# Shared forward block common to eight tiles instead of four, loops unrolled over eight tiles, and a reordered prologue in a fused graph kernel

### Which function is being tuned?

```python
xn = layernorm(x)
# relational graph layer
xw = einsum('nd,rdh->nrh', xn, W_rel)             # 16 relations
agg = segment_sum(xw[src, edge_type], dst, 6250)  # 206250 edges
gnn = relu(agg + xn @ W_self + bias)
# mixing layer: q, k, v of xn; column-normalised k2, row-normalised q2
mix = (v + q2 @ (k2.T @ v) / sqrt(N)) @ W_out + b_out
x = x + gnn + mix
# shared MLP plus 4 gated experts (top 2) on layernorm(x)
out = x + ffn(layernorm(x))
```

### What does the change do?

The shared block is common to eight tiles (`GROUP = 8`), and the loops over tiles on GpSimd and TensorE are unrolled over eight. The prologue is changed as well. The issue of the three edge ranges and the row differences (`steps`) change places on GpSimd among the table subtractions `ln_pool`. On VectorE the window bounds come before the first statistics and the row search behind the second chunk. The spans of one tile and of each member of a group come out of matmuls with a difference matrix. The swap of the two halves of block 17 is done by TensorE while it turns the block. The source copy comes before the last normalisation, and the flag is summed before the keys are turned. `st` and `rfb` lie in the tile `u_g`.

```diff
--- before.py
+++ after.py
@@ -28,6 +28,7 @@
 SHARED = FWD - 1
+GROUP = 8
...
@@ -101,8 +104,8 @@
     return isinstance(t, int) and t == T - 1 and b >= TAIL_TB
 
 
-def shared_got(four, place):
-    return four * (16 * (4 * RB - 3)) + 16 * (RB if place < 0 else 2 * RB + (RB - 1) * place)
+def shared_got(group, place):
+    return group * (16 * (GROUP * RB - GROUP + 1)) + 16 * (RB if place < 0 else 2 * RB + (RB - 1) * place)
...
             for c in range(NC_P):
                 ln_in(c)
-                if c == 1:
+                if c == 3:
                     sp.dma_start(rows, dst.rearrange("(r c) -> r c", c=ROW)).then_inc(s["list_in"], 16)
             for c in range(NC_P - 1):
...
+            ln_pool(0)
+            pool.wait_ge(s["tail_in"], 6 * 16)
+            pool.wait_ge(s["start_ready"], 1)
+            for full, own in ((dst, dst_g), (src, src_g), (etype, typ_g)):
+                pool.indirect_dma_start(own, None, full[0:E // HALF * HALF].rearrange("(r c) -> r c", c=HALF),
+                                        bass.IndirectOffsetOnAxis(ap=ei[0:HALVES, 1:2], axis=1),
+                                        bounds_check=E - HALF, oob_is_err=False).then_inc(s["edges_got"], 16)
+            ln_pool(1)
+            ln_pool(2)
             pool.wait_ge(s["list_in"], 16)
             pool.wait_ge(s["next_in"], 16)
             pool.memset(steps[:, ROW - 1:ROW], 0).then_inc(s["order_made"], 1)
...
-            for c in range(NC_P - 1):
+            for c in range(3, NC_P - 1):
                 ln_pool(c)
...
-                with pool.Fori(0, T // 4 - 1) as k:
-                    for place in range(4):
-                        gather(4 * k + (1 + place), 1 - place % 2, own, k, place)
-                for place in range(4):
-                    gather(T - 4 + place, 1 - place % 2, own, T // 4 - 1, place)
+                with pool.Fori(0, T // GROUP - 1) as k:
+                    for place in range(GROUP):
+                        gather(GROUP * k + (1 + place), 1 - place % 2, own, k, place)
+                for place in range(GROUP):
+                    gather(T - GROUP + place, 1 - place % 2, own, T // GROUP - 1, place)
 
...
             def ln_scale(c):
                 ln_rstd(c)
+                if c < 2:
+                    dve.scalar_tensor_tensor(nbias[:, c, :], mv[:, c, :, 0], -1.0, rstd[:, c, :], ALU.mult,
+                                             ALU.mult).then_inc(s["ln_scaled"], CH)
+                    return
                 for j in range(CH):
                     dve.tensor_scalar(nbias[:, c, j:j + 1], mv[:, c, j, 0:1], rstd[:, c, j:j + 1], -1.0, ALU.mult,
...
-            ln_stats(0)
-            ln_scale(0)
-            ln_stats(1)
-            ln_scale(1)
-            ln_stats(2)
-            dve.wait_ge(s["row_got"], 16)
-            row_f = srcf_g[:, 0:ROW]
-            link(dve.tensor_scalar(row_f, row_f.bitcast(I32), anchor, None, ALU.is_lt, ALU.add,
-                                   accum_out=ec[hv, 5:6]))
-            link(dve.scalar_tensor_tensor(ec[hv, 6:7], ec[hv, 4:5], float(ROW), ec[hv, 5:6], ALU.mult, ALU.add))
-            dve.tensor_scalar(ei[hv, 1:2], ec[hv, 6:7], shift, 0.0, ALU.add, ALU.max)\
-                .then_inc(s["start_ready"], 1)
-            ln_scale(2)
-            ln_stats(3)
-            ln_scale(3)
-            ln_stats(4)
-
...
             for j, (fwd, bwd, none) in enumerate(((fwd_lo, bwd_lo, -FAR), (fwd_hi, bwd_hi, FAR))):
@@ -961,66 +954,62 @@
                 link(dve.scalar_tensor_tensor(win[hv, j, 0:BWD], win[hv, 2 + j, 0:BWD], is_bwd, fwd[:, 0:BWD],
                                               ALU.mult, ALU.add))
                 link(dve.scalar_tensor_tensor(win[hv, j, BWD:FWD], is_bwd, none, fwd[:, BWD:FWD], ALU.mult, ALU.add))
+            t8 = slice(0, T + 1 - GROUP)
+            link(dve.tensor_tensor(group_c[hv, SPAN_C:SPAN_C + T], ident[hv, T:HALVES], ident[hv, 0:T], ALU.subtract))
+            link(dve.memset(group_c[0:1, MORE_C:MORE_C + T - 1], 0.0))
+            link(dve.memset(group_c[0:1, MORE_C + T - 1:MORE_C + T], PAD_EDGES))
+            link(dve.tensor_reduce(group_c[t8, LEAD_C:LEAD_C + 1], ident[t8, 1:T + 1 - GROUP:GROUP], AX.X, ALU.add))
+            ln_stats(0)
+            ln_scale(0)
+            ln_stats(1)
+            ln_scale(1)
...
+            link(dve.tensor_scalar(ec[hv, 6:7], ec[hv, 4:5], float(ROW), ec[hv, 5:6], ALU.mult, ALU.add))
+            dve.tensor_scalar(ei[hv, 1:2], ec[hv, 6:7], shift, 0.0, ALU.add, ALU.max)\
+                .then_inc(s["start_ready"], 1)
+            ln_stats(2)
+            ln_scale(2)
+            ln_stats(3)
+            ln_scale(3)
+            ln_stats(4)
+
+            lead, edges, shares = group_c[t8, LEAD_C:LEAD_C + 1], win[t8, 2, 0:GROUP], win[t8, 2, GROUP:GROUP + 2]
+            needs = win[t8, 3, 0:2 * GROUP].rearrange("p (c k) -> p c k", c=2)
+            link(dve.memset(span, FAR))
...
+            link(dve.tensor_copy(edges, banks[7][t8, 1:2 * GROUP:2]))
+            link(dve.scalar_tensor_tensor(edges, banks[7][t8, 0:2 * GROUP:2], float(ROW), edges, ALU.mult, ALU.add))
+            in_pairs = edges.rearrange("p (k c) -> p c k", c=2)
+            link(dve.tensor_scalar(needs[:, :, 0:GROUP // 2], in_pairs, float(2 * BWD * P), None, ALU.is_gt))
+            for c in range(2):
+                link(dve.tensor_scalar(needs[:, 1 - c, GROUP // 2:GROUP], in_pairs[:, c, :], float(2 * BWD * P + P // 2), None,
+                                       ALU.is_gt))
+            link(dve.tensor_reduce(shares, needs, AX.X, ALU.add))
+            link(dve.tensor_scalar(bad[t8, 4:6], shares, 1.0, lead, ALU.is_gt, ALU.mult))
             ln_scale(5)
             ln_stats(6)
-
...
+            dve.wait_ge(s["edges_got"], 48)
+            dve.tensor_copy(srcf_g, src_g).then_inc(s["srcf_ready"], 1)
+            dve.wait_ge(s["srcf_ready"], 1)
             ln_normal(6)
             dve.wait_ge(s["places_made"], 1)
             link(dve.tensor_scalar(places[hv, :], places[hv, :], span, FAR, ALU.is_ge, ALU.mult))
 
 
...
-
-            def swap_halves(own):
-
-                left, right = own[:, BWD * P:BWD * P + P // 2], own[:, BWD * P + P // 2:HALF]
-                link(dve.tensor_tensor(swap, right, left, ALU.subtract))
-                link(dve.scalar_tensor_tensor(left, swap, turned_row, left, ALU.mult, ALU.add))
-                link(dve.scalar_tensor_tensor(right, swap, straight_row, right, ALU.mult, ALU.add))
-
-            swap_halves(srcf_g)
-            dve.nop().then_inc(s["edges_kf"], 1)
...
-            swap_halves(key_g)
             dve.nop().then_inc(s["edges_kf"], 1)
...
             dve.wait_ge(s["flag_sum"], 1)
-            link(dve.tensor_reduce(flag_f[:, :], banks[2][0:1, 0:4], AX.X, ALU.add))
+            link(dve.tensor_reduce(flag_f[:, :], banks[7][0:1, 24:30], AX.X, ALU.add))
             dve.tensor_copy(flag[:, :], flag_f[:, :]).then_inc(s["flag_ready"], 1)
...
-            fours = [slice(first, first + T - 4, 4) for first in (1, 2, 3, 4)]
-            mine, apart = gate[:, 0:T // 4], gate[:, T // 4:2 * (T // 4)]
-            for other in fours[1:]:
+            members = [slice(first, first + T - GROUP, GROUP) for first in range(1, GROUP + 1)]
+            mine, apart = gate[:, 0:T // GROUP], gate[:, T // GROUP:2 * (T // GROUP)]
+            for other in members[1:]:
                 link(dve.tensor_scalar(mine, key_t[:, other, SHARED], FAR / 2, None, ALU.is_lt))
-                link(dve.tensor_tensor(apart, idx_t[:, other, SHARED], idx_t[:, fours[0], SHARED], ALU.subtract))
+                link(dve.tensor_tensor(apart, idx_t[:, other, SHARED], idx_t[:, members[0], SHARED], ALU.subtract))
                 link(dve.tensor_tensor(apart, apart, mine, ALU.mult))
-                link(dve.tensor_tensor(idx_t[:, fours[0], SHARED], idx_t[:, fours[0], SHARED], apart, ALU.add))
+                link(dve.tensor_tensor(idx_t[:, members[0], SHARED], idx_t[:, members[0], SHARED], apart, ALU.add))
             dve.nop().then_inc(s["turned_k"], 1)
...
+            for k in range(GROUP + 1):
+                n, first = (T + 1 - GROUP, k) if k < GROUP else (T, 0)
+                own = banks[7][0:n, 2 * k:2 * k + 2]
+                mm(own, group_c[0:HALVES, SPAN_C + first:SPAN_C + first + n], ec[0:HALVES, 4:6], start=True, stop=False,
+                   skip_group_check=True)
+                last = mm(own[:, 1:2], group_c[0:1, MORE_C + first:MORE_C + first + n], ones[0:1, 0:1], start=False,
+                          stop=True, skip_group_check=True)
             last.then_inc(s["spans_ready"], 1)
 
             def turn(k, source, bank):
                 for j in range(min(4, FWD - 4 * k)):
                     b = 4 * k + j
-                    last = nc.tensor.transpose(bank[:, j * P:j * P + HALVES], source[:, b * P:(b + 1) * P],
-                                               ident[0:HALVES, 0:HALVES])
+                    own = bank[:, j * P:j * P + HALVES]
```

(111 more changed lines are left out.)

6 lines of the change are left out of this document (removed).

### What does the profiler show before the change?

One profiled execution on the slowest core, in us unless ns is written; L12 is line 12 of the kernel. 1 busy time (PEld: TensorE's weight loads), 2 busy tenths in 40 slices (PEclk: granted clock), 3 DMA queues, 4 the chain that ended last, 5 costly groups with the idle time before them and its releaser, 6 DMA issues.

```text
span 2253.8 us, 53017 instructions
## 1 busy us (share of the span) xinstructions
PE 1969.0 (87%) x18196; PEld 1624.4 (72%) x18196; DVE 1248.3 (55%) x4450; ACT 719.6 (32%) x1807; POOL 1665.5 (74%) x1754
## 2 busy tenths in 40 slices
PE   0369888888888889999999999999999999999998
PEld 0257666676666668878877787787887787787886
DVE  7666556545645655554554565465455455545544
ACT  5423222323322322332332333233233233333323
POOL 5677777777777777777777777777777777777771
PEclk9979999999989999999999999999999999999999
DMA  8655445445544544444444444444444444444441
GB/s 257 198 149 151 135 139 147 138 132 145 148 132 139 151 129 126 138 127 118 138 127 121 137 126 122 132 131 121 125 137 122 126 134 124 126 130 128 126 122 43
DMA packets 156330, 304.11 MB, mean 135 GB/s; under 512 B 37171, under 2 KB 99868, under 8 KB 155855
## 3 DMA queue, kind: packets, MB, share of 16 engines
q0 software_dynamic: 80912, 223.07, 35.2%
q1 hardware_dynamic: 73604, 78.18, 10.7%
q10 hardware_dynamic: 1630, 0.04, 0.0%
HBM read 269.34 MB, written 31.83 MB: 134 GB/s over the span
## 4 chain that ended last, share of the span: by engine, by line
PE 52%; POOL 19%; issue 10%; DVE 9%; DMA 7%; ACT 2%; DVEq 0%; POOLq 0%; SPq 0%; ACTq 0%
POOL ring L593 19%; PE bank L1497 13%; PE bank L1521 13%; PE bank L1524 6%; DMA ring<-table,idx_now 5%; PE bank L1511 3%; PE bank L1641 3%; PE bank L1544 2%; DVE hot L1123 2%; PE bank L1636 2%; PE bank L1620 1%; PE bank L1666 1%; DVE s_lo L1144 1%; PE bank L1632 1%; DMA ring<-x 1%
## 5 line engine op out<-in xcount | busy, mean ns | idle before, releaser
L593 POOL DMA_INDIRECT ring<-table,idx_now x1675 | 1614.6, 964 | 504.0 <-issue 458.0
L1497 PE MATMUL bank<-hot,ring 128*128 128x256 f16 (+10 forms) x9392 | 780.5, 237 | 135.0 <-DMA ring<-table,idx_now 92.4
L1497 PEld LDWEIGHTS bank<-hot,ring 128*128 128x128 f16 x9392 | 673.2, 99 | 211.0 <-DVE hot L1123 72.3
L1123 DVE TENSOR_SCALAR hot<-iota,key_now,hot_v 128x272 f16<-128x272 f16 (+8 forms) x1711 | 508.3, 349 | 17.6 <-PE bank L1497 1.5
L1521 PE MATMUL bank<-wr,s_hi 128*128 128x256 f16 x3136 | 372.0, 279 | 0.0
L1521 PEld LDWEIGHTS bank<-wr,s_hi 128*128 128x128 f16 x3136 | 314.7, 100 | 57.6 <-issue 9.1
L758 ACT ACTIVATE s_hi<-bank 128x512 f16<-128x512 f32 x392 | 212.0, 593 | 283.9 <-PE bank L1497 276.1
L1144 DVE SCALAR_TENSOR_TENSOR s_lo<-s_hi,bank 128x512 f16<-128x512 f16 x392 | 250.4, 679 | 38.4 <-ACT s_hi L758 38.0
L1155 DVE SCALAR_TENSOR_TENSOR u_g<-bank,x_g 128x256 f32<-128x256 f32 x49 | 20.6, 421 | 309.8 <-PE bank L1524 291.0
L1524 PE MATMUL bank<-wr,s_lo 128*128 128x256 f16 x1568 | 187.2, 273 | 0.0
L1524 PEld LDWEIGHTS bank<-wr,s_lo 128*128 128x128 f16 x1568 | 153.3, 98 | 17.9
(11 more groups left out here) (262 smaller groups left out, 2039.6 us busy)
## 6 DMA issues: line engine op xcount, KB each, us to landing
ring<-table,idx_now POOLq DMA_INDIRECT x1675
work<-table SPq DMA_DIRECT2D x49, 128.0 KB
xnt_d<-work SPq DMA_DIRECT2D x49, 128.0 KB
xnt_g<-xnt_d SPq DMA_DIRECT2D x49, 128.0 KB
q2nt_d<-work SPq DMA_DIRECT2D x49, 128.0 KB
work<-q2nt_d SPq DMA_DIRECT2D x49, 128.0 KB
x_g<-x SPq DMA_DIRECT2D x48, 128.0 KB
out<-work SPq DMA_DIRECT2D x48, 128.0 KB
```

The lines of the kernel that those rows point to most:

```text
L593: pool.indirect_dma_start(ring[:, b, :], None, own, bass.IndirectOffsetOnAxis(ap=idx_now[:, parity, b:b + 1], axis=0), oob_is_err=False)\
L1123: dve.tensor_scalar(hot[:, b % OH, 0:w], iota16[:, lo * R:hi * R], key_now[:, b:b + 1], hot_v[:, b % BLOCKS:b % BLOCKS + 1], ALU.is_equal, ...
L1497: last = mm(banks[2 * (q % 2) + h][:, (l - q * BANK_N) * R:(r - q * BANK_N) * R], ring[:, b, part * D + h * P:part * D + (h + 1) * P], hot ...
```

### How fast was the old version?

| what | before |
|---|---|
| time, median of 3 runs | 2257.14 us (2256.74 to 2262.03) |
| profiled execution | 2255.4 us, span 2253.8 us |
| PE busy | 1969.0 us (87%) |
| DVE busy | 1248.3 us (55%) |
| ACT busy | 719.6 us (32%) |
| POOL busy | 1665.5 us (74%) |
| L593 gathers (POOL) | 1675, mean 964 ns of one, 1614.6 us busy, idle before 504.0 us (458.0 of it "issue") |
| L1497 block matmuls (PE) | 9392, mean 237 ns |
| mean granted TensorE clock | 0.961 of full speed |
| chain that ended last | PE 52%, POOL 19%, issue 10%, DVE 9%, DMA 7%, ACT 2% |

### What was predicted before the run?

GpSimd's back-to-back gathers were taken to set the end, through their number and the first one's start. From 2257.1 us, 7.6 us for gathers and 9 us for the start gave 2240.5 us; predicted 2241 us, range 2232 to 2250.

### Faster or slower?

New time over old: 0.9902, so faster.

The kernel takes 2234.99 us after the change (median of 4 runs, 2233.27 to 2239.4) against 2258.57 us before (2256.74 to 2262.03). The ratio is 0.9902 with a 95% interval of 0.988 to 0.9923: 1% faster. The profiled spans are 2231.8 us and 2253.8 us, 22.0 us apart.

A forecast was written before the change was run, and what follows sets the result against it.

The forecast's parts named there:

- Six gathers, 7.6 us: GpSimd's main loop: groups of eight leave out 42 shared gathers instead of 36, six fewer at 1.26 us each, 7.6 us.
- TensorE saves nothing: Tile loop: TensorE still multiplies the shared block for every tile, so no gain there; the gather engine paces it.
- The start, 9 us forecast: Prologue: the first gather, at 81 us and waiting for the flag, comes 5 + 3 + 2 - 1 = 9 us earlier.
- The block of VectorE behind GpSimd: Prologue: window subtraction held 9.63 us behind GpSimd's subtractions; moved earlier, half comes back elsewhere, 5 us won.
- Halves to TensorE: Prologue before the flag: swapped halves move from VectorE to TensorE, saving some 3 us.
- flag ahead of the keys: End of the prologue: the flag no longer waits for the turned keys, saving about 2 us.
- The source copy ahead of the last normalisation: Late prologue: moving the copy ahead makes the last table store 3 us later, taking back about 1 us.
- Edge ranges that land too late: Prologue, strongest way to slower: VectorE waits for the ranges, start moves to about 100 us, 2268 us; slower in all 0.05.
- the general branch: Less likely rival: two tiles of eight need the same shared half, the flag sends the kernel there, many times longer.

### Why was the prediction right?

**The main cause.** GpSimd issues the gathers back to back, 0.96 us each on average and 0.30 us between them, and it never waits longer than 0.3 us for anything. So the end of the kernel moves with the number of gathers and with the time of the first one. Of the 22.0 us between the profiled spans, 13.3 us are the earlier start (81.67 to 68.35 us) and 7.4 us are six gathers fewer (2128.8 to 2121.4 us from first to last). With the group of eight alone the first gather came at 82.71 us, the stretch took 2120.5 us, and the kernel 2246.8 us against 2257.2. With the new prologue alone the first gather came at 66.8 us, the stretch took 2128.2 us, and the kernel 2244.6 us against 2257.2.

**Six gathers, 7.6 us: right.** The stretch became 7.4 us shorter with the whole change and 8.3 us with the group alone. That TensorE saves nothing, having the same 9392 block matmuls, was right too and did not matter. The doubled unrolling gave at most about 1 us.

**The start, 9 us forecast, 13.3 us measured: right in kind, too small in size.** One instruction splits it: ScalarE's copy of the fifth chunk's high half. In the kernel before, it stood behind the normalisation of that chunk, which had waited 9.33 us for VectorE's factors, and these for the held window subtraction; after, it waits for the store of the first chunk, whose buffer it needs (the pieces of the table take turns in four buffers). Timelines of ScalarE, before and after:

```profile
48.79 3.55 ACT L694 ACTIVATE late<-late,nbias,rstd 128x256 f32<-128x256 f32 x7 [9.33 <-DVE nbias L910]
52.58 1.68 ACT L702 ACTIVATE ring<-late 128x1792 f16<-128x1792 f32 x1
```

```profile
45.64 1.70 ACT L708 ACTIVATE ring<-late 128x1792 f16<-128x1792 f32 x1 [3.99 <-DMA table<-ring]
```

| kernel | fifth copy, us | its wait for the first store | copy to first gather |
|---|---|---|---|
| before | 52.58 | none | 29.09 |
| group of eight alone | 53.62 | none | 29.09 |
| windows early | 49.14 | 4.65 | 29.02 |
| windows and row search early | 46.70 | 3.04 | 29.01 |
| after | 45.64 | 3.99 | 22.71 |
| new prologue alone | 44.07 | 2.44 | 22.71 |
| after, with GpSimd's old order | 49.80 | 5.06 | 22.62 |
| after, with halves and flag put back | 46.32 | 4.99 | 26.07 |

So of the 13.3 us, 6.9 us are the copy that comes earlier, and 6.4 us the way from it to the first gather. The first gather follows the copy to 0.1 us among kernels that are alike behind it. The terms:

- *The block of VectorE behind GpSimd, 5 us after half comes back: mis-sized, and what limits it was not seen.* That half comes back was a guess. The copy came 6.9 us earlier. With the window instructions alone moved forward the next two-input instruction was held for 3.95 us, so the block does move on; but the start, 3.5 us earlier, followed the store of the first chunk. With the row search moved forward as well the held time fell to 0.69 us and the start was 6.0 us earlier. The row search then no longer stands behind the third chunk of x, and the edge ranges and the first store, which come after it, go out earlier (the store at 32.52 instead of 37.06 us). The new order on GpSimd adds to it: the first store is issued at 21.46 us instead of 35.81 us in the kernel before, but its buffer is free only at 45.64 us.
- *Halves to TensorE, 3 us, and flag ahead of the keys, 2 us: 5 us forecast, 3.4 us measured.* With both put back the first gather came 4.0 us later, 0.7 us of them by the later store. The flag gave 2.4 us (its wait for TensorE 0.28 instead of 2.70 us), and of the halves the key swap 0.9 us. The source swap gave nothing, since VectorE now waits 2.66 us for ScalarE at that place. The 1.15 us read as the price of the swap's first subtraction was mostly a block too: the same instruction on the keys takes 0.23 us, and 70.09 us is within GpSimd's last table subtractions, which end at 71.16 us.
- *The source copy ahead of the last normalisation, 1 us lost: not borne out.* Behind the fifth copy 3.0 us are won beside the halves and the flag. One instruction with two inputs in the old check of the groups was held there for 3.56 us and is gone, the last normalisation is held instead (5.64 instead of 2.35 us), and the source copy partly fills a wait for ScalarE. What each gives was not separated.

The bias of the first two chunks in one instruction each (0.17 instead of 0.94 us) can't have helped much: right behind it VectorE stood 2.87 us for the gathered rows.

How long instructions are held is not what they cost. Each held instruction less its length when it runs free adds up to 15.6 us before (window subtraction 9.63 - 0.18, group check 3.56 - 0.15, source copy 3.17 - 1.36, first swap 1.15 - 0.23) and to 8.6 us after (group check 2.18 - 0.16, source copy 3.90 - 1.36, last normalisation 5.64 - 2.35, keys 3.34 - 2.56). But with the halves and the flag put back the source copy was not held (1.36 us), VectorE then stood 2.56 us for ScalarE, and the last normalisation began at 52.13 us instead of 52.49 us. So a held instruction has a price only as far as its engine would not have waited for another one anyway.

**The rivals.** Edge ranges that land too late did not come about: they were issued 5.3 us earlier, because it is the row search, not GpSimd, that held them before (GpSimd waited 7.41 us for it). The flag stayed zero, and the general branch was not taken.

**The end of the kernel, not forecast, 1.3 us.** It is rather spread than an effect: the stretch after the last gather varied from 41.9 to 45.3 us among all kernels, and the two longest were one with the old prologue and one with the new.

**The source of the 1.6 us left** between the profile's 22.0 us and the medians' 23.6 us is not known; the runs of one kernel spread over 5 to 6 us. Against the forecast (16.6 us, measured 23.6) the start gave 4.3 us more, the end 1.3 us, the rest 1.6 us, and the gathers 0.2 us less.

### What carries over to other kernels?

When one engine issues without a break from its first instruction to its last, price a change by two numbers, how many issues go away and how much earlier the first comes, and look for the second in the prologue. A long instruction time on a tiny operand is a wait: look at what the other engine runs at that time, and expect the wait to hop to the next instruction of the same kind when you move the first. Then ask what waits last once the block is gone. Moving one such instruction took away 9.5 us of hold and gave 3.5 us at the start (6.5 us by the medians of the times), since another engine then waited for a store to free its buffer; with that store issued 4.5 us earlier the start came 2.5 us earlier still. To be rid of the hold itself, rewrite the instructions as tensor_scalars of one column or with an input in PSUM: these were not held in any run.

### What did the runs show of the hardware?

**Which VectorE instructions GpSimd's table subtractions hold.** Held until the subtraction ended, or, where the next one followed without a break, until the last of the row ended: two inputs from SBUF (98x17: 9.63 us, over the ends of two subtractions; 49x1: 3.95 us, over the end of one; 46x1: 3.56 us), a tensor_scalar of several columns from SBUF (42x8: 2.18 us, to 43.19 us, while GpSimd's subtraction ran from 39.59 to 43.16 us), and the 98x2304 cast (3.90 us, 1.36 us free). Not held: the batch statistics (2.37 to 2.38 us for seven either way), one-column tensor_scalars from SBUF (0.14 to 0.15 us), and a scalar_tensor_tensor with one input in PSUM (0.16 us at 40.82 us, within the same subtraction). The Trainium skill, SBUF — State Buffer, section "Who interferes with whom", says that two SBUF inputs on VectorE contend with a GpSimd instruction that reads SBUF, that a tensor_scalar or cast in a two-port mode does as well, and that whoever is first has the ports for the whole instruction. This case's traces agree, with the numbers above, though no trace shows in which mode a tensor_scalar or cast ran. The third also shows in the other direction, in the timeline of GpSimd of the changed kernel with the old halves and flag:

```profile
48.09 4.70 POOL L538 TENSOR_TENSOR ring<-late,ring 128x1792 f16<-128x1792 f32 x1 [5.26 <-ACT ring L708]
```

There VectorE's cast began at 47.98 us and took 1.36 us, and the subtraction, otherwise 3.58 us, took 4.70 us.

**A store that is issued much earlier frees its buffer only a little earlier.** The first table store was issued at 21.46 us after the change, and ScalarE could use its buffer at 45.64 us; with GpSimd's old order it was 33.59 and 49.80 us. So 12.1 us at the issue became 4.2 us at the landing, in these two executions. The DMA engines were busy throughout in that time (mean busy share 1.0 from 10 to 40 us after the change). In three kernels that issue it at 21.4 to 21.5 us the buffer came free at 44.07, 45.64 and 46.32 us, a spread of 2.2 us that passes on to the start, so a difference of 2 us between the starts of two single profiles shows little.

**The end of the kernel was longest where the granted clock was lowest.** The busy time and granted clock (the third figure from the right, before DMA share and GB/s) of the last 15 to 17 us, of the kernel after:

```profile
2217.00:2231.80 14.80, 9.70 (x56) 7.73 (x54) 3.96 (x20) 4.89 (x14) 0.00 (x0) 0.78 0.03 8
```

and of the one with the windows early:

```profile
2236.00:2252.50 16.50, 11.95 (x51) 9.23 (x51) 3.95 (x20) 3.73 (x13) 0.00 (x0) 0.60 0.02 7
```

The last tile's feed-forward steps wait for VectorE and ScalarE in between, and TensorE is idle there for 3.2 us at once, in both kernels. After the change the pair of matmuls L1661, at 2226.72 us, takes 0.69 us at a granted clock of 1.00 (2.4 GHz); with the windows early the same pair (L1663), at 2245.68 us, takes 1.22 us at 0.50 (1.2 GHz). With a granted clock of 0.60 to 0.63 over the last 15 us the stretch after the last gather is 45.0 to 45.3 us (two kernels), with 0.73 to 0.89 it is 41.9 to 43.4 us (six). Among these six the order isn't strict: the kernel before has 0.81 and 43.4 us. This is as large as some of the effects that were looked for here, so the table's start and stretch were used and not the spans.
